# Reordering the start-up of a fused FFN, attention, FFN kernel: bias rows, diagonal of u, GELU table, filler matmuls

**Trace summary.** How to read it: one execution, slowest core, us unless ns; L and a number is a source line. 1 busy time by engine, 2 the same in 40 slices (tenths; PEclk the granted TensorE clock), 3 DMA queues, 4 the chain that set the end, 5 groups by cost and what they waited for, 6 DMA issues and landing times.

```text
span 764.6 us, 25092 instructions
## 1 busy us (share of the span) xinstructions
PE 734.0 (96%) x9298; PEld 528.4 (69%) x9298; DVE 660.0 (86%) x2105; ACT 640.4 (84%) x1420; POOL 645.3 (84%) x753
## 2 busy tenths in 40 slices
PE   4889999999999999999999999999999999999987
PEld 2455777677667777587667776577776876777765
DVE  8799878987989788887989879898898879899976
ACT  5687889888998889987998889988898889986673
POOL 6356879989998989989999899989899899997791
PEclk9799999999999999999999999999999999999999
DMA  7022513343243423454053432535134440534431
GB/s 200 13 67 48 126 31 87 84 86 86 44 112 72 85 60 71 91 108 100 3 126 72 86 86 44 113 72 107 38 76 95 99 99 16 113 72 101 98 44 30
DMA packets 99618, 60.33 MB, mean 79 GB/s; under 512 B 74622, under 2 KB 86400, under 8 KB 99496
## 3 DMA queue, kind: packets, MB, share of 16 engines
q1 hardware_dynamic: 99336, 58.19, 35.8%
q10 hardware_dynamic: 160, 0.52, 0.2%
HBM read 4.74 MB, written 2.10 MB: 9 GB/s over the span
## 4 chain that ended last, share of the span: by engine, by line
PE 73%; ACT 11%; DVE 9%; issue 3%; POOL 2%; DMA 1%; SPq 0%; DVEq 0%; ACTq 0%; POOLq 0%
PE ps L1087 13%; PE ps L1088 13%; PE ps L1089 13%; PE ps L1218 8%; PE ps L1244 7%; PE ps L1245 7%; PE ps L1200 5%; ACT qk L1023 3%; PE ps L1246 3%; ACT pt L1048 2%; DVE masked L1586 2%; PE ps L1104 1%; ACT hid L965 1%; POOL pt_l L843 1%; PE ps L1114 1%
## 5 line engine op out<-in xcount | busy, mean ns | idle before, releaser
L843 POOL TENSOR_TENSOR pt_l<-pt 128x512 f16<-128x512 f32 x366 | 321.5, 907 | 35.1 <-ACT pt L1048 33.4
L1586 DVE CUSTOM_DVE_ANT_0 masked<-ps,causal_row 128x512 f16<-128x512 f32 x448 | 192.1, 486 | 26.2 <-PE ps L1218 25.3
L1048 ACT ACTIVATE pt<-ps 128x512 f32<-128x512 f32 (+1 forms) x384 | 174.7, 535 | 17.5 <-PE ps L1246 14.5
L869 POOL TENSOR_TENSOR qkn<-qkn,rs 128x512 f32<-128x512 f32 x128 | 129.9, 1043 | 29.3 <-ACT rs L987 28.6
L1244 PE MATMUL ps<-qk 128*128 128x512 f16 (+3 forms) x512 | 146.7, 300 | 0.0
L1245 PE MATMUL ps<-qk 128*128 128x512 f16 (+3 forms) x512 | 146.6, 299 | 0.0
L1087 PE MATMUL ps<-v_buf,pt 128*128 128x65 f16 x1280 | 129.8, 194 | 2.6 <-POOL pt_l L843 1.2
L1088 PE MATMUL ps<-v_buf,pt 128*128 128x65 f16 x1280 | 129.8, 194 | 0.0
L1089 PE MATMUL ps<-v_buf,pt_l 128*128 128x65 f16 x1280 | 129.6, 194 | 0.0
L1087 PEld LDWEIGHTS ps<-v_buf,pt 128*128 128x128 bf16 x1280 | 118.0, 98 | 8.4 <-issue 4.9
L1088 PEld LDWEIGHTS ps<-v_buf,pt 128*128 128x128 bf16 x1280 | 117.5, 98 | 1.8
(11 more groups left out here) (212 smaller groups left out, 1968.8 us busy)
## 6 DMA issues: line engine op xcount, KB each, us to landing
qk<-qk SPq DMA_DIRECT2D x128, 128.0 KB, 2.4
qk<-qk SPq DMA_DIRECT2D x62, 256.0 KB, 3.7
x_in<-in_L_attn_x SPq DMA_DIRECT2D x8, 256.0 KB, 3.0
out<-x_out SPq DMA_DIRECT2D x7, 256.0 KB, 2.4
qk<-qk SPq DMA_DIRECT2D x1, 1024.0 KB, 8.1
qk<-gtt SPq DMA_DIRECT2D x64, 8.0 KB
qk<-nmt SPq DMA_DIRECT2D x64, 2.0 KB
y_hl<-ytt SPq DMA_TRANSPOSE x62, 3.2
```

The costliest lines, as they stand in the source:

```text
L843: g.tensor_tensor(pt_l[:, h % 2, c], pt[:, h % 2, c], pt_h[:, h % 2, c], ALU.subtract).then_inc(s_pt_l, 1)
L869: g.tensor_tensor(qk, qk, r.unsqueeze(4).broadcast_to([P, 2, 2, 2, D]), ALU.mult).then_inc(s_qkn, 1)
L1048: a.activation(pt[:, h % 2, c], ps[:, j, 0:width], ACT.Exp).then_inc(s_exp, 1)
L1586: ins = d.tensor_tensor_reduce(masked[:, part.unit(s, i)[0], col:col + (ib + 1) * P], part.bank(s, i)[:, col:col + (ib + 1) * P], causal_r ...
```

**Starting point.**

| what | value |
|---|---|
| time, median of 3 runs (lowest to highest) | 766.03 us (764.91 to 766.18) |
| the profiled execution's own time / its span | 766.36 us / 764.6 us |
| TensorE (PE) matmul busy | 734.0 us, 96% |
| VectorE (DVE) / ScalarE (ACT) / GpSimd (POOL) busy | 660.0 / 640.4 / 645.3 us |
| TensorE in the first two of 40 slices (19 us each) | 4 and 8 tenths busy, clock 9 and 7 tenths |

**Reference program.**

```python
def ffn(x, W1, b1, W2, b2, scale):          # hidden width 512
    lt = x[:, 1:17]; even, odd = lt[:, ::2], lt[:, 1::2]
    m1 = (even[:, :4, :, None] * odd[:, :4, None, :]).reshape(B, 512, 128)
    m2 = (even[:, 4:, :, None] * odd[:, 4:, None, :]).reshape(B, 128, 512)
    h = gelu(x @ W1.T + scale * einsum('bsd,bhd->bsh', x, m1) + b1)
    return h @ W2.T + scale * einsum('bsh,boh->bso', h, m2) + b2

def attn(x, Wq, Wk, Wv, Wproj, q_rms_w, k_rms_w, omega, u):   # 16 heads of 64
    q, k = rmsnorm(heads(x @ Wq)) * q_rms_w, rmsnorm(heads(x @ Wk)) * k_rms_w
    v = heads(x @ Wv)
    gate = softplus(einsum('bthd,hd->bht', k, u / norm(u)) / 8)
    bias = -max(i - j, 0) * softplus(omega) * slopes * gate[j], causal
    return (softmax(q @ k.T / 8 + bias) @ v) @ Wproj

x = x + 0.5 * ffn(layernorm(x), ...)
x = x + attn(layernorm(x), ...)
x = x + 0.5 * ffn(layernorm(x), ...)
```

**Modification.** In the lead, GpSimd makes the bias rows right after u's length, ahead of the first FFN's lower weights, and clears the constant rows behind these; the diagonal of u waits until VectorE has made all four lower parts of the hidden layer. ScalarE splits the first attention weights ("wq", 0) before it takes the transposed input, and loads the GELU table before it copies the second FFN weights. TensorE's product with the diagonal moves behind six of the projection blocks. The fillers of 8 and 10 matmuls among the projections go; 10 stand after the FFN's output, 3 after the transposed attention input, and 6 after the first heads' transposes, beside the 6 that were there.

```diff
--- before.py
+++ after.py
@@ -28,15 +28,16 @@
     "tensor": {
         "lead": [
             ("zt", "a", NEXT), ("setup", NEXT), ("m", "a", NEXT), ("warm", 0, 6, NEXT), ("h", "a", NEXT),
-            ("out", "a", NEXT), ("uu", NEXT), ("zt", "att", NEXT), ("qk", 0, 0, NEXT), ("qk", 0, 1, NEXT),
-            ("qk", 0, 2, NEXT), ("qk", 0, 3, NEXT), ("qk", 1, 0, NEXT), ("qk", 1, 1, NEXT), ("warm", 1, 8, NEXT),
-            ("qk", 1, 2, NEXT), ("v", 0, 0, NEXT), ("qk", 1, 3, NEXT), ("v", 0, 1, NEXT), ("warm", 1, 10, NEXT),
-            ("gl", 0, NEXT), ("t", 0, NEXT), ("t", 1, NEXT), ("qk", 2, 0, NEXT), ("gr", 0, NEXT), ("t", 2, NEXT),
-            ("t", 3, NEXT), ("qk", 2, 1, NEXT), ("qk", 2, 2, NEXT), ("a", 0, NEXT), ("qk", 2, 3, NEXT),
-            ("a", 1, NEXT), ("qk", 3, 0, NEXT), ("a", 2, NEXT), ("a", 3, NEXT), ("v", 0, 2, NEXT), ("qk", 3, 1, NEXT),
-            ("nm", 0, NEXT), ("qk", 3, 2, NEXT), ("a", 4, NEXT), ("v", 0, 3, NEXT), ("qk", 3, 3, NEXT),
-            ("a", 5, NEXT), ("s", 0, NEXT), ("a", 6, NEXT), ("s", 1, NEXT), ("gl", 1, NEXT), ("a", 7, NEXT),
-            ("t", 4, NEXT), ("v", 1, 0, NEXT), ("nm", 1, NEXT), ("pv", 0, NEXT), ("t", 5, NEXT), ("t", 6, NEXT),
+            ("out", "a", NEXT), ("warm", 1, 10, NEXT), ("zt", "att", NEXT), ("warm", 1, 3, NEXT), ("qk", 0, 0, NEXT),
+            ("qk", 0, 1, NEXT), ("qk", 0, 2, NEXT), ("qk", 0, 3, NEXT), ("qk", 1, 0, NEXT), ("qk", 1, 1, NEXT),
+            ("uu", NEXT), ("qk", 1, 2, NEXT), ("v", 0, 0, NEXT), ("qk", 1, 3, NEXT), ("v", 0, 1, NEXT),
+            ("gl", 0, NEXT), ("t", 0, NEXT), ("t", 1, NEXT), ("warm", 1, 6, NEXT), ("qk", 2, 0, NEXT),
+            ("gr", 0, NEXT), ("t", 2, NEXT), ("t", 3, NEXT), ("qk", 2, 1, NEXT), ("qk", 2, 2, NEXT), ("a", 0, NEXT),
+            ("qk", 2, 3, NEXT), ("a", 1, NEXT), ("qk", 3, 0, NEXT), ("a", 2, NEXT), ("a", 3, NEXT), ("v", 0, 2, NEXT),
+            ("qk", 3, 1, NEXT), ("nm", 0, NEXT), ("qk", 3, 2, NEXT), ("a", 4, NEXT), ("v", 0, 3, NEXT),
+            ("qk", 3, 3, NEXT), ("a", 5, NEXT), ("s", 0, NEXT), ("a", 6, NEXT), ("s", 1, NEXT), ("gl", 1, NEXT),
+            ("a", 7, NEXT), ("t", 4, NEXT), ("v", 1, 0, NEXT), ("nm", 1, NEXT), ("pv", 0, NEXT), ("t", 5, NEXT),
+            ("t", 6, NEXT),
         ],
         "first": [
             ("s", 2, THIS), ("t", 7, THIS), ("gr", 1, THIS), ("pv", 1, THIS), ("v", 1, 1, THIS), ("s", 3, THIS),
@@ -94,8 +95,8 @@
     },
     "scalar": {
         "lead": [
-            ("ln1", "a", NEXT), ("sel", NEXT), ("setup", NEXT), ("zt", "a", NEXT), ("wq", 0, NEXT), ("m", "a", NEXT),
-            ("gp", "a", NEXT), ("h", "a", NEXT), ("wq", 1, NEXT), ("wq", 2, NEXT), ("ln1", "att", NEXT), ("wo", NEXT),
+            ("ln1", "a", NEXT), ("sel", NEXT), ("setup", NEXT), ("wq", 0, NEXT), ("zt", "a", NEXT), ("gp", "a", NEXT),
+            ("m", "a", NEXT), ("h", "a", NEXT), ("wq", 1, NEXT), ("wq", 2, NEXT), ("ln1", "att", NEXT), ("wo", NEXT),
             ("zt", "att", NEXT), ("qk", 0, 0, NEXT), ("qk", 0, 1, NEXT), ("qk", 0, 2, NEXT), ("qk", 0, 3, NEXT),
             ("qkn", 0, 0, NEXT), ("qkn", 0, 1, NEXT), ("qk", 1, 0, NEXT), ("qk", 1, 1, NEXT), ("qk", 1, 2, NEXT),
             ("v", 0, 0, NEXT), ("qkn", 1, 0, NEXT), ("qk", 1, 3, NEXT), ("v", 0, 1, NEXT), ("qkn", 1, 1, NEXT),
@@ -217,7 +218,7 @@
     },
     "gpsimd": {
         "lead": [
-            ("ul", NEXT), ("clear", NEXT), ("m", "a", NEXT), ("b2", NEXT), ("ud", NEXT), ("wvl", NEXT), ("wol", NEXT),
+            ("ul", NEXT), ("b2", NEXT), ("m", "a", NEXT), ("clear", NEXT), ("ud", NEXT), ("wvl", NEXT), ("wol", NEXT),
             ("qkn", 0, 0, NEXT), ("qkn", 0, 1, NEXT), ("qkn", 1, 0, NEXT), ("qkn", 1, 1, NEXT), ("gate", 0, NEXT),
             ("qkn", 2, 0, NEXT), ("qkn", 2, 1, NEXT), ("qkn", 3, 0, NEXT), ("pl", 0, NEXT), ("qkn", 3, 1, NEXT),
             ("gate", 1, NEXT),
@@ -826,6 +827,7 @@
 
             def diagonal_u(part, s, b):
                 pool.wait_ge(s_u_unit, 1)
+                pool.wait_ge(s_hid_l_dve, FB)
                 pool.wait_ge(s_const, 13)
                 g.tensor_tensor(udiag[:, :, :], usq[:, :].unsqueeze(1).broadcast_to([H, H, D]),
                                 ident[0:H, 0:H].unsqueeze(2).broadcast_to([H, H, D]), ALU.mult).then_inc(s_udiag, 1)
@@ -887,7 +889,7 @@
 
             def bias_rows(part, s, b):
                 pool.wait_ge(s_wffn, 16 * 7)
-                pool.wait_ge(s_w_l["a"], 1)
+                pool.wait_ge(s_unorm, 1)
                 top, low = slice(0, 1), slice(LO_ROW, LO_ROW + 1)
                 g.tensor_scalar(b2rows[top, :, :], b2ld[top, :].unsqueeze(1).broadcast_to([1, TB, C]), W_UP, None, ALU.mult).then_inc(s_b2_top, 1)
                 g.tensor_scalar(b2cut[low, :], b2ld[low, :], W_UP, None, ALU.mult).then_inc(s_b2_cut, 1)
```

**Outcome.** The edit hardly moved the run time (-0.47%).

The changed kernel takes 761.77 us, median of 5 runs (761.21 to 762.62), against 765.80 us for the kernel before on the same chip (764.74 to 766.18). The ratio is 0.9953, with a 95% interval of 0.9938 to 0.9968: faster by 2.5 to 4.7 us of 765.8.

A forecast was written before the change was run, and what follows sets the result against it. It took the lead's chain of engines waiting on each other as the bound, with TensorE busy 96% of the span. 2.2 + 1.2 + 1.0 + 0.4 - 0.8 = 4.0 us gave 762.2 us, range 760.2 to 764.8.

The forecast's parts named there:

- GpSimd blocks VectorE; taking that away is worth 2.2 us: Lead, hidden layer's four subtractions, 5.12 us: bias rows earlier and diagonal behind them take off about 2.2 us.
- The GELU table's 1.28 us load, moved into a wait, adds 1.2 us: Lead, ScalarE: loading the table while waiting for the second weights starts GELU about 1.2 us sooner.
- The clock gives 1.0 us and the fillers' going 0.4 us: Projections, 30 to 36 us, clock 0.56: fillers ahead give about 1 us; removing ten fillers on the chain gives 0.4 us.
- The displaced GpSimd work costs 0.8 us: Lead: bias rows beside VectorE's setup, clearing beside the subtractions, diagonal beside the next weight remainder cost about 0.8 us.
- The gain of the lead is passed on whole: After the lead: the 4.0 us reach the end almost whole, since no engine has other work to fill in.
- The way to the other side, that the displaced work blocks as long as before and the late diagonal holds back the gate weights: Lead: GpSimd work blocks VectorE at its new places, late diagonal delays gate weights; time 767 us; slower given 0.05.

**Why the prediction was right, and where its sum was not.**

The prediction of 762.2 us, faster by 4.0 us, met 761.77 us, with the path and the main mechanism right. The sum was not borne out term by term. The largest term, GpSimd's, was about the size forecast. The others are worth something together, but not each by itself as the sum had them: either could be left out at no cost that the time shows. With intervals of about 1 us to each side, that the total met within 0.5 us is partly luck.

The main cause is the order of work on GpSimd: in the change, the bias rows come first, the clearing of the constant rows behind the first weights' remainder, and the diagonal of u behind VectorE's four subtractions (GpSimd's part; ScalarE's part is the GELU table, TensorE's the fillers and the place of the product with the diagonal). Before, VectorE's four subtractions for the lower parts of the hidden layer ran beside the last bias row (1.14 us) and the diagonal of u (2.23 us) on GpSimd, and lasted 5.12 us; with the bias rows early and the diagonal behind them they last 2.54 us. With GpSimd's part taken out of the changed kernel the time rose from 761.77 to 763.73 us; neither of the other parts cost anything when taken out (761.95 and 761.69 us). Put alone into the kernel before, it gave a ratio of 0.9974 (0.9962 to 0.9987), 2.0 us, and by itself it moved the first addition to x from 24.52 to 21.20 us. So it carries about half of the 3.6 us. The other half is the other two parts together: without GpSimd's part they leave 1.7 us of gain (0.7 to 2.7).

Step by step:

- *GpSimd blocks VectorE; taking that away is worth 2.2 us.* The mechanism was right, and so was the size: 2.0 us alone in the kernel before, 1.96 us lost by the medians when taken out of the changed one. The first addition moved by more, 3.32 us with this part alone. The subtractions then end at 20.15 instead of 22.46 us, 2.31 us earlier, and the rest is clock: before, the last three quarters of the output's matmuls, which waited for the subtractions, ran almost wholly at half clock (0.11 us apart against 0.06). The Trainium skill, "SBUF — State Buffer", section "SBUF: two separate sides", says that GpSimd and VectorE share a pair of ports that one of them holds for its whole instruction, and that a VectorE operation with two SBUF inputs is affected only by GpSimd work that reads SBUF. The traces agree: the subtractions, two SBUF inputs each, waited beside the diagonal, which reads, and ran at full pace beside the clearing, which only writes (2.55 us for four, in the changed kernel with the gate factors moved behind them).
- *The GELU table's 1.28 us load, moved into a wait, adds 1.2 us.* In the time this step missed: GELU did start 1.1 us earlier (15.52 against 16.62 us), but with the table put back the changed kernel took 761.95 us, the same. What the step left out is a second input of the FFN's output, the second weights' remainder. In the trace of the changed kernel that was held beside the clearing until 18.15 us, so an earlier GELU could not show: the addition came at 20.99 us, against 21.19 us with the table put back. Where the hold was short, the step is there as forecast: without TensorE's part the addition came at 19.96 us, 1.24 us before the 21.20 us with GpSimd's part alone. The trace with ScalarE's part alone shows 2.03 us, since there too the output's matmuls kept full clock; that clock can be won only once, so the effects of two parts on the addition do not simply add up. How often the hold is the long one is not known.
- *The clock gives 1.0 us and the fillers' going 0.4 us.* In the time this cannot be seen either. With TensorE's list of before, everything else changed, the kernel took 761.69 us (ratio 0.9946, 0.9929 to 0.9964). The granted clock from 30 to 36 us did rise from 0.56 to 1.00 (before, most of the stretch at 1.2 GHz; after, all of it at 2.4), and GpSimd's first normalization of the heads came 4.95 us earlier, 1.4 more than the addition's 3.53. Much of it was given back: the product with the diagonal, now behind six projections, let VectorE's gate weights wait 0.77 us for it, and the first head remainders came 4.01 us earlier; then TensorE, idle for 2.14 us, fell to half clock, and the six new fillers took 2.74 us instead of the 1.46 they took with the GELU table put back. From the first addition to the first exponential the four kernels traced with this part take 41.76 us on average and the four without it 42.60 us: 0.8 us of the 1.4.
- *The displaced GpSimd work costs 0.8 us.* The kind was right, the places were not. The bias rows beside the normalization of x cost 0.3 us (the first copy of w1 starts at 10.61 instead of 10.30 us). The diagonal beside the next weights' remainder cost VectorE nothing (1.22 us against 1.21); here GpSimd was the one that waited, 2.76 us for 2.23. The clearing was the dear one: it held a small fp32 copy into omj from 15.35 to 18.15 us, and TensorE started the FFN's output at 18.21 us. With the gate factors, and so that copy, moved behind the subtractions, it started at 17.19 us beside the same clearing; that kernel still took 763.39 us, since the factors then met the diagonal.
- *The gain of the lead is passed on whole.* Right for the changed kernel: the first exponential is 3.85 us earlier, and what follows took 699.17 us before and 698.43 us after in the profiled executions. It need not hold in each execution: with the gate factors behind the subtractions, what follows took 701.95 us in the one that was profiled, with a granted clock of 0.83 from 730 to 750 us.
- *The way to the other side, that the displaced work blocks as long as before and the late diagonal holds back the gate weights.* Each happened once, the first for one copy and the second for 0.77 us, and neither for the total.

Open: why each of the other two parts could be left out beside GpSimd's at no cost (gains of 4.0 and 4.1 us), though without both of them 2.0 us was left. One cause is seen: with both out, TensorE's product waits 1.93 us for the diagonal in front of the transposes, which start 0.7 us late, and either part takes that away. The intervals of about 1 us to each side leave the rest unsettled. Part of it may be the trace of the kernel before, which is of an execution 1.47 us above that kernel's median in the later runs.

**What to carry to other kernels.**

Take parts of a change out one at a time and also together: here two parts cost nothing when either was left out, yet without both nearly half of the gain was gone, by the medians. Before adding a saving to another, look which input of the next operation comes last once both are made; here it was no longer the one that both sped up. Place GpSimd work against what VectorE runs at that time, operation by operation: in this kernel one that reads SBUF held up two-input subtractions, and a long clearing held up a small fp32 copy that other work stood behind. Filler matmuls that raise the clock in one stretch can leave a low clock in the next, so judge them by the time of the whole.

**What the runs showed of the hardware that was not expected.**

- A held operation holds the end of those behind it, but not their start. The copy from 15.35 us, the two operations behind it and the first subtraction started at their plain spacing, and all ended at about 18.15 us, when the clearing was done. A long record there is a wait for the operation in front.
- With the copy and the clearing starting within 0.02 us of the same times, that copy was held for 2.80 us in the trace of the changed kernel and for 1.01 us in three others (the kernels without ScalarE's part, without TensorE's part, and with GpSimd's part alone): until the last of four clearings, or until about the end of the second.
- It goes both ways: the diagonal took 2.76 us beside a weights' remainder on VectorE, and 1.89 to 2.23 us otherwise.
- The Trainium skill, "ScalarE: Activation LUTs", section "What ACT_TABLE_LOAD costs", gives about 1283 ns for a table load and about 1380 ns of draining for every switch. The load is 1.28 us here too; the draining is not seen: before, GELU started at 16.62 us, 0.01 us behind a load that had itself started 0.02 us behind the operation in front of it.
